# Where ScalarE casts a slot's probabilities among the evictions of the projections (cross attention of a perceiver block)

## The chip, the cores and the metric

The kernel runs on one core of a Trainium2 chip. The metric is the device time of one execution in microseconds (us). Engines are named TensorE (PE in the profile, PEld for its weight loads), VectorE (DVE), ScalarE (ACT), GpSimd (POOL) and SyncE (SP), which here issues the DMAs.

## The reference

Two perceiver layers work on 16 batches of 64 queries of width 512, against a context of 1601 rows of width 256. The change is in the first part of layer 0, a cross attention with 16 heads:

```python
qh = (q @ Wq + bq).reshape(B, LQ, 16, 32).transpose(0, 2, 1, 3)   # q = layernorm(x), (16, 64, 512)
kh = (k @ Wk + bk).reshape(B, LKV, 16, 32).transpose(0, 2, 1, 3)  # k = v = ctx_512, (16, 1601, 256)
vh = (v @ Wv + bv).reshape(B, LKV, 16, 32).transpose(0, 2, 1, 3)
scores = jnp.einsum('bhqd,bhkd->bhqk', qh, kh) * scale
attn = jax.nn.softmax(scores, axis=-1)
out = jnp.einsum('bhqk,bhkd->bhqd', attn, vh)
x = x + out.transpose(0, 2, 1, 3).reshape(B, LQ, 512) @ Wo + bo
...
```

After it come a state-space mixer, a block-sparse feed-forward, and in layer 1 a cross attention, a causal attention and a quantized feed-forward.

## The kernel before

`cross0_batches` computes the attention of layer 0 for all 16 batches. Its unit of work is a pair of heads of one batch: 64 queries of two heads fill the 128 partitions, 1604 keys (four quarters of 401, 400, 400 and 400, with padding) the free dimension. Every operand goes as a high and a low bf16 part, so that each product takes three matmuls.

A batch has 8 slots, p = 0 to 7, one for each pair (`batch_plan`). While the pairs of batch b are attended, the keys and values of batch b + 1 are projected. These 29 projection groups (`PROJ`: K groups of 128 columns of keys' features by 400 keys, V groups of 128 keys by 512 features) are cut over the slots as 4, 4, 3, 4, 3, 4, 3, 4 (`CUTS`). In one slot:

- TensorE does the scores of pair p (`scores_of`, L557), which wait for the exp of the pair before, since there is one set of score banks; then the slot's projection groups (`project`, L540), each into one of three PSUM banks (`ring`), which wait until the low part of the group three before has been taken out (`ring_free`); then the products of the pair two slots back (`products`, L573). In slot 2 of every batch but the first comes `folded` (L585, L592), which gathers the output of the batch before in one more bank of the ring: the group called `out`.
- VectorE does the maximum of the scores (L740), the sum of an earlier product (`summed`, L720), then for each projection group the low part (`project_lo`, L704 for K and L710 for V), which needs the high part; of the slot's second group it does the high part too (`vector`, L692, L696). For `out` it multiplies into `catT` (L751). Last in the slot is the reciprocal of the row sum (`inverse`, L716).
- ScalarE does the high parts of the other groups (`project_hi`, L618 for K and L622 for V), the exp of the scores (`exps`, L629, behind it the read of the row sum), and the cast of the probabilities to bf16 (`high`, L647), and for `out` a copy (L669) with a bias after it in the next slot (`biased`, L637).
- POOL makes the low part of the probabilities (L516) when ScalarE's cast is done, and splits the context of the next batches in two (L482, L489). SyncE then issues the two transposing DMAs of the pair (L456, L458), which `products` needs two slots later.

Each engine takes its instructions in the order in which they are written. ScalarE's order in a slot is set by `todo = [exps, high]` and the counter `seen`, which counts all groups of the slot, VectorE's second among them: at the second group (`seen == EXP_AFTER`, with `EXP_AFTER = 1`) comes `exps`; at an `out` the next of `todo`; what is left of `todo` after the last group comes at the end. So in a slot of four projection groups ScalarE did: high part 0, exp, high part 2, high part 3, cast. In a slot of three: high part 0, exp, high part 2, cast. In slot 2 with `out`: high part 0, exp, high part 2, cast, copy of `out`. Batch 15 projects nothing; its slot 2 has `out` as its only group, and there ScalarE did: exp, copy of `out`, cast. A last plan (b = 16) has no pairs and an empty `todo`.

Of the kernel before, what the change touches and what calls it, by code (L numbers as in the profile page):

```python
# [35 lines left out]
def turned(c):  # L36

    return c * NROW // 4
# [278 lines left out]
EXP_AFTER = 1  # L317
# [28 lines left out]
def ring_events(b, p):  # L346

    g = RING_BASE[b] + sum(1 for s in PLANS[b][:p] for e in s if e[0] != "pv")
    groups = 0
    for e in PLANS[b][p]:  # L350
        if e[0] == "pv":
            yield e, None, False
        else:
            yield e, g, groups == EXP_AFTER and b < B
            g += 1
            groups += 1
# [7 lines left out]
def cross0_batches(k, ident, qT, wk, wv, bk, catT, bvT, wo):  # L364
    nc, d = k.nc, k.d
    with ExitStack() as ctx:
# [244 lines left out]
        @block.scalar  # L611
        def _(act):
            def project_hi(n, par, g):
                kind, c, m = PROJ[n]
                act.wait_ge(ring_full, g + 1)
                if kind == "K":
                    n0, w = QW * c, QUARTERS[c][1]
                    nc.scalar.activation(kT[:, par, 0, m, n0:n0 + w], ring[g % RING][:, 0:w], ACT.Identity,  # L618
                                         bias=bk[:, KD * turned(c) + m:KD * turned(c) + m + 1]).then_inc(hi_done, 1)
                else:  # L620
                    kw = PTILES[m][1]
                    nc.scalar.copy(v[0:kw, par, m, :, 0, :],  # L622
                                   ring[g % RING][0:kw, :].rearrange("p (h d) -> p h d", h=H)).then_inc(hi_done, 1)

            def exps(g):
                act.wait_ge(max_done, g + 1)
                if g >= 2:
                    act.wait_ge(pl_done, g - 1)
                nc.scalar.activation(prob[:, g % 2, :].rearrange("p (c n) -> p c n", n=QW), scores, ACT.Exp,  # L629
                                     bias=nmax[:, g % 2:g % 2 + 1],  # L630
                                     accum_out=rsum[:, g % NINV:g % NINV + 1]).then_inc(exp_done, 1)

            def biased(b, g):
                act.wait_ge(ring_free, g + 1)
                for n in range(4):
                    tile = catT[:, n, L * b:L * b + L]
                    nc.scalar.activation(tile, tile, ACT.Identity, bias=bvT[:, n:n + 1])  # L637

            shifted = []

            def high(g):
                act.wait_ge(exp_done, g + 1)
                if g >= 2:
                    act.wait_ge(th_in[g % 2], 16 * (g // 2))
                elif g == 0:
                    act.wait_ge(set_ph, 4)
                nc.scalar.copy(ph[:, g % 2, 0, 0:NKP], prob[:, g % 2, :]).then_inc(ph_done, 1)  # L647

            for n in range(NPROJ):
                project_hi(n, 0, n)  # L650
            for b, plan in enumerate(PLANS):
                for p in range(len(plan)):
                    pair = NPAIR * b + p
                    while shifted:
                        biased(*shifted.pop())
                    todo = [exps, high] if b < B else []
                    seen = 0
                    for e, g, vector in ring_events(b, p):
                        if g is None:
                            continue  # L660
                        if seen == EXP_AFTER and todo:
                            todo.pop(0)(pair)
                        elif e[0] == "out" and todo:
                            todo.pop(0)(pair)
                        seen += 1
                        if e[0] == "out":
                            act.wait_ge(hi_done, g)
                            act.wait_ge(ring_full, g + 1)
                            nc.scalar.copy(shares, ring[g % RING][:, 4 * L:8 * L]).then_inc(hi_done, 1)  # L669
                            shifted.append((e[1], g))  # L670
                            continue
                        if vector:
                            continue
                        act.wait_ge(hi_done, g)
                        project_hi(e[1], 1 - b % 2, g)
                    for do in todo:
                        do(pair)
            biased(*shifted.pop())
# [1751 lines left out]
```

## Time and profile before

| | |
|---|---|
| median of 3 runs | 1827.65 us (1824.86 to 1828.46) |
| the profiled execution | 1828.46 us, its span 1826.7 us |
| TensorE busy | 1605.7 us, 88% of the span |
| VectorE busy | 1173.5 us, 64% |
| ScalarE busy | 914.9 us, 50% |
| POOL busy | 803.4 us, 44% |

The span is what the profiler recorded between the first and the last instruction; the execution's own time is 1.8 us longer. Ends of matmuls are modelled, so that a busy TensorE is not one at its peak. A row of a timeline gives the start, the duration, and in brackets the idle time of the engine before it and what ended it; a row may merge several instructions (x2).

### The profile page before, as it was taken

The page shows a single profiled execution, that of the slowest core. Times are in us where ns is not written, and L with a number is a line of the kernel's source. Part 1 is how long each engine was busy: PE and PEld are TensorE (multiplying, and loading weights), DVE is VectorE, ACT ScalarE, POOL GpSimd, SP SyncE. Part 2 cuts the span into 40 slices and gives each one's busy share as a digit, 9 for nine tenths or more (in the row PEclk, how much of TensorE's full clock was granted, in tenths as well). Part 3 has the DMA queues.
Part 4 walks back from the last instruction along what each step waited for, and adds up shares of the span by engine and source line. Part 5 has one row for each costly group of instructions (what it writes and reads, how often), then busy time and mean ns, then how long its engine had stood idle before and what let it go on. Part 6 is the DMA issues. An engine that isn't in the chain of part 4 may idle for free. (4 is left out here: it accounts for less than half of the span.)

```text
span 1826.7 us, 34146 instructions
## 1 busy us (share of the span) xinstructions
PE 1605.7 (88%) x13913; PEld 834.3 (46%) x14024; DVE 1173.5 (64%) x1983; ACT 914.9 (50%) x1261; POOL 803.4 (44%) x402
## 2 busy tenths in 40 slices
PE   4799999999999999984889899899889989699349
PEld 2345555555555555543446453354334444344124
DVE  4478888888888888873455467788312221626881
ACT  1178778877887878774173133311112222228750
POOL 2258888888888878864008424422000000003310
PEclk9899999999999999995899889999899999799769
DMA  3469999999999999998317532243829942000001
GB/s 112 116 134 190 189 198 188 190 192 193 193 193 194 194 190 194 189 168 145 106 39 229 186 142 64 73 139 112 339 88 391 390 184 91 0 1 1 0 1 47
DMA packets 517544, 273.31 MB, mean 150 GB/s; under 512 B 443777, under 2 KB 495489, under 8 KB 514321
## 3 DMA queue, kind: packets, MB, share of 16 engines
q1 hardware_dynamic: 517392, 271.18, 61.7%
q8 instruction: 108, 1.77, 0.4%
q14 instruction: 44, 0.35, 0.1%
HBM read 138.74 MB, written 22.54 MB: 88 GB/s over the span
## 5 line engine op out<-in xcount | busy, mean ns | idle before, releaser
L516 POOL TENSOR_TENSOR x<-x_prob,x 128x1604 bf16<-128x1604 f32 x128 | 413.8, 3232 | 162.0 <-ACT x L647 162.0
L740 DVE TENSOR_REDUCE x_negmax<-x_score 128x1 f32<-128x1604 f32 x128 | 233.7, 1826 | 22.7 <-PE x_score L557 12.6
L540 PE MATMUL x_ring<-x_ctx_hi,wk_split 128*128 128x400 bf16 (+1 forms) x1024 | 218.3, 335 | 9.5 <-POOL x_ctx_lo L489 9.3
L629 ACT ACTIVATE x_prob<-x_score,x_negmax 128x1604 f32<-128x1604 f32 x128 | 204.8, 1600 | 23.6 <-DVE x_negmax L740 18.8
L540 PE MATMUL x_ring<-wv_split,x_ctx_hi 128*128 128x512 bf16 (+1 forms) x770 | 200.3, 379 | 9.7 <-issue 7.0
L647 ACT CAST x<-x_prob 128x1604 bf16<-128x1604 f32 x128 | 195.2, 1525 | 0.2
L704 DVE SCALAR_TENSOR_TENSOR x_kT<-x_ring,bk,x_kT 128x400 bf16<-128x400 f32 (+1 forms) x256 | 162.3, 634 | 37.6 <-ACT x_kT L618 29.9
L710 DVE TENSOR_TENSOR x_v<-x_ring,x_v 128x512 bf16<-128x512 f32 (+1 forms) x208 | 143.7, 691 | 52.5 <-ACT x_v L622 49.7
L618 ACT ACTIVATE x_kT<-x_ring,bk 128x400 bf16<-128x400 f32 (+1 forms) x196 | 116.1, 592 | 83.4 <-PE x_ring L540 82.7
L573 PE MATMUL x_pv<-x_pT,x_v 128*64 128x128 bf16 (+1 forms) x3328 | 123.2, 227 | 29.5 <-DMA x_pT<-x 20.4
L540 PEld LDWEIGHTS x_ring<-x_ctx_hi,wk_split 128*128 128x128 bf16 x1024 | 94.2, 97 | 98.0 <-issue 20.7
L573 PEld LDWEIGHTS x_pv<-x_pT,x_v 128*64 128x64 bf16 (+1 forms) x3328 | 102.0, 113 | 79.5 <-issue 61.4
L622 ACT CAST x_v<-x_ring 128x512 bf16<-128x512 f32 (+1 forms) x148 | 86.5, 585 | 97.4 <-PE x_ring L540 97.4
L2107 PE MATMUL g_bank<-g_x_split,g_w 128*128 128x512 bf16 x564 | 126.3, 385 | 8.3 <-DVE g_x_split L2206 7.8
L540 PE MATMUL x_ring<-x_ctx_lo,wk_split 128*128 128x400 bf16 (+1 forms) x512 | 129.3, 334 | 0.0
L2073 POOL MEMSET g_round<- 128x1 f32 x1 | 0.1, 99 | 289.0 <-POOLq L1771 289.0
L540 PEld LDWEIGHTS x_ring<-wv_split,x_ctx_hi 128*128 128x128 bf16 (+1 forms) x832 | 77.4, 99 | 102.2 <-DVE x_kT L704 9.6
L540 PE MATMUL x_ring<-wv_split,x_ctx_lo 128*128 128x512 bf16 (+1 forms) x415 | 123.5, 379 | 0.1
L489 POOL TENSOR_TENSOR x_ctx_lo<-x_stage,x_ctx_hi 128x802 bf16<-128x802 f32 (+1 forms) x64 | 106.3, 1662 | 15.8 <-DVE x_ctx_hi L685 14.5
L2117 PE MATMUL g_bank<-g_wd,g_w 128*128 128x512 bf16 x282 | 63.9, 387 | 52.4 <-DVE g_w L2290 52.1
L557 PE MATMUL x_score<-x_kT,x_q_rows 32*64 32x400 bf16 (+1 forms) x3072 | 94.8, 346 | 1.7 <-ACT x_prob L629 1.7
L482 POOL TENSOR_TENSOR x_ctx_hi<-x_stage,x_zero 128x800 bf16<-128x800 f32 (+1 forms) x60 | 91.3, 1521 | 7.7 <-PE x_ring L540 6.9
(317 smaller groups left out, 2541.5 us busy)
## 6 DMA issues: line engine op xcount, KB each, us to landing
y_ctx<-in_ctx SPq DMA_DIRECT2D x16, 1664.0 KB, 10.4
y_ctxT<-in_ctxT SPq DMA_DIRECT2D x16, 1601.0 KB, 13.9
x_stage<-in_ctxT SPq DMA_DIRECT2D x48, 400.0 KB, 4.3
x_q_rows<-q_rows SPq DMA_DIRECT2D x64, 128.0 KB, 3.4
m_xT<-in_L_ffn_w SPq DMA_DIRECT2D x16, 512.0 KB, 4.5
ffn_w_parts<-m_xT SPq DMA_DIRECT2D x32, 256.0 KB, 2.6
x_stage<-in_ctxT SPq DMA_DIRECT2D x16, 401.0 KB, 4.7
x_pT<-x SPq DMA_TRANSPOSE x256, 4.4
```

Of the source, the lines that this page charges most:

```text
L489: pool.tensor_tensor(clo[:, :, at], stage[:, c % 2, :, 0:n], chi[:, :, at], ALU.subtract).then_inc(clo_done, 1)
L516: pool.tensor_tensor(ph[:, g % 2, 1, 0:NKP], prob[:, g % 2, :], ph[:, g % 2, 0, 0:NKP], ALU.subtract).then_inc(pl_done, 1)
L540: last = pe.matmul(out_, lhs, rhs, start=(i == 0), stop=(i == len(steps) - 1))
L557: last = pe.matmul(score[L * u:L * u + L, 512 * c:512 * c + w], qp[rows, par, a, hq, p // 2, :], kT[rows, par, hk, p // 2, QW * c:QW * c + w],
L573: last = pe.matmul(pv[L * h:L * h + L, 0:2 * L], v[0:kw, vpar, t, 2 * pp + h, :, :].rearrange("p s d -> p (s d)"), pT[0:kw, u, :, t, L * h ...
L618: nc.scalar.activation(kT[:, par, 0, m, n0:n0 + w], ring[g % RING][:, 0:w], ACT.Identity, bias=bk[:, KD * turned(c) + m:KD * turned(c) + m ...
L629: nc.scalar.activation(prob[:, g % 2, :].rearrange("p (c n) -> p c n", n=QW), scores, ACT.Exp, bias=nmax[:, g % 2:g % 2 + 1], accum_out=rs ...
L647: nc.scalar.copy(ph[:, g % 2, 0, 0:NKP], prob[:, g % 2, :]).then_inc(ph_done, 1)
L704: dve.scalar_tensor_tensor(kT[:, par, 1, m, n0:n0 + w], ring[g % RING][:, 0:w], bk[:, KD * turned(c) + m:KD * turned(c) + m + 1], kT[:, pa ...
L710: dve.tensor_tensor(v[0:kw, par, m, :, 1, :], ring[g % RING][0:kw, :].rearrange("p (h d) -> p h d", h=H), v[0:kw, par, m, :, 0, :], ALU.su ...
L740: dve.tensor_reduce(nmax[:, pair % 2:pair % 2 + 1], scores, mybir.AxisListType.XY, ALU.max, negate=True).then_inc(max_done, 1)
L2107: last = pe.matmul(banks[2 + n % NB_G][:], wt[:, hw, j, m * P:(m + 1) * P], xs[:, hx, j, 512 * c:512 * c + 512], start=(i == 0 and j == 0) ...
```

## The change

In slots with at least four groups, the second entry of `todo` is taken at the fourth group, whatever that is, and an `out` no longer takes one by itself.

```diff
--- before.py
+++ after.py
@@ -660,7 +660,7 @@
                             continue
                         if seen == EXP_AFTER and todo:
                             todo.pop(0)(pair)
-                        elif e[0] == "out" and todo:
+                        elif seen == EXP_AFTER + 2 and todo:
                             todo.pop(0)(pair)
                         seen += 1
                         if e[0] == "out":
```

## Rows read from the trace of the kernel before

**Rows 1.** The page's strips: the span in 40 slices, busy share in tenths.

```profile
PE   4799999999999999984889899899889989699349
PEclk9899999999999999995899889999899999799769
```

**Rows 2.** Busy time by engine in a stretch of 47 us, with clock and DMA.

```profile
406.00:453.00 47.00, 46.36 (x610) 25.29 (x618) 40.53 (x63) 37.69 (x51) 38.26 (x17) 1.00 1.03 193
```

**Rows 3.** The waits, 124 to 812 us: total, times, longest.

```profile
POOL x L516 <- ACT x L647: 129.8, 116, 2.5
...
PE x_pv L573 <- DMA x_pT<-x: 1.6, 4, 0.6
```

**Rows 4.** Timeline of ScalarE, slots 2 to 5 of a batch: start, duration.

```profile
405.29 1.53 ACT L647 CAST x<-x_prob 128x1604 bf16<-128x1604 f32 x1
406.72 0.37 ACT L669 COPY x<-x_ring 128x256 f32<-128x256 f32 x1
...
409.38 1.60 ACT L629 ACTIVATE x_prob<-x_score,x_negmax 128x1604 f32<-128x1604 f32 x1 [0.25 <-DVE x_negmax L740]
...
416.98 0.58 ACT L622 CAST x_v<-x_ring 128x512 bf16<-128x512 f32 x1 [0.41 <-PE x_ring L540]
...
420.32 1.60 ACT L629 ACTIVATE x_prob<-x_score,x_negmax 128x1604 f32<-128x1604 f32 x1
...
421.91 0.59 ACT L618 ACTIVATE x_kT<-x_ring,bk 128x400 bf16<-128x400 f32 x1
422.68 0.60 ACT L618 ACTIVATE x_kT<-x_ring,bk 128x400 bf16<-128x400 f32 x1 [0.18 <-PE x_ring L540]
423.17 1.52 ACT L647 CAST x<-x_prob 128x1604 bf16<-128x1604 f32 x1
...
453.72 0.38 ACT L669 COPY x<-x_ring 128x256 f32<-128x256 f32 x1
```

**Rows 5.** Timeline of VectorE, slots 2 to 5 of the same batch.

```profile
407.47 0.15 DVE L716 RECIPROCAL x_rowinv<-x_rowsum 128x1 f32<-128x1 f32 x1
407.54 1.81 DVE L740 TENSOR_REDUCE x_negmax<-x_score 128x1 f32<-128x1604 f32 x1
...
412.97 1.83 DVE L740 TENSOR_REDUCE x_negmax<-x_score 128x1 f32<-128x1604 f32 x1
...
418.21 0.15 DVE L716 RECIPROCAL x_rowinv<-x_rowsum 128x1 f32<-128x1 f32 x1
...
418.46 1.83 DVE L740 TENSOR_REDUCE x_negmax<-x_score 128x1 f32<-128x1604 f32 x1
...
423.86 0.15 DVE L716 RECIPROCAL x_rowinv<-x_rowsum 128x1 f32<-128x1 f32 x1
...
424.17 1.83 DVE L740 TENSOR_REDUCE x_negmax<-x_score 128x1 f32<-128x1604 f32 x1 [0.16 <-PE x_score L557]
```

**Rows 6.** Timeline of TensorE, slots 5 and 6.

```profile
417.67 0.72 PE L557 MATMUL x_score<-x_kT,x_q_rows 32*64 32x401 bf16 x24
...
422.53 0.92 PE L573 MATMUL x_pv<-x_pT,x_v 128*64 128x128 bf16 x26
...
423.38 0.72 PE L557 MATMUL x_score<-x_kT,x_q_rows 32*64 32x401 bf16 x24
```

**Rows 7.** Timeline of batch 15, slot 2.

```profile
826.39 1.60 ACT L629 ACTIVATE x_prob<-x_score,x_negmax 128x1604 f32<-128x1604 f32 x1 [2.62 <-DVE x_negmax L740]
...
827.32 1.60 PE L573 MATMUL x_pv<-x_pT,x_v 128*64 128x128 bf16 x26 [2.88 <-DMA x_pT<-x]
...
830.72 0.83 PE L557 MATMUL x_score<-x_kT,x_q_rows 32*64 32x401 bf16 x24
830.91 0.37 ACT L669 COPY x<-x_ring 128x256 f32<-128x256 f32 x1 [2.83 <-PE x_ring L592]
831.18 1.53 ACT L647 CAST x<-x_prob 128x1604 bf16<-128x1604 f32 x1
```

**Rows 8.** Busy time by engine in batch 15; the number after POOL's is the clock.

```profile
824.00:830.00 6.00, 3.12 (x58) 1.95 (x46) 2.03 (x2) 1.69 (x2) 3.07 (x1) 0.50 1.01 172
```

## The prediction

> **What bounds the kernel now.** I read the strips of the page first [rows 1]. From slice 3 to slice 17 TensorE stands at 9 tenths or more at full clock. That is the stage the diff touches: 128 head pairs of layer 0's cross attention, about 108 us to 870 us. Its steady part repeats: the copy of L669, once a batch, starts at 406.72 and at 453.72 us [rows 4], so a batch takes 47.0 us, and I cut the stage into stretches of that length [rows 2]. In the one shown TensorE is busy 46.4 of 47.0 us at clock 1.00, the other engines 38 to 41. The longest waits of this part belong to engines that wait for TensorE or for one another; TensorE itself waits 1.6 us for the transposes, in four places between 124 and 812 us [rows 3]. So TensorE alone sets the pace, and the other engines have slack on average. The question is whether the slack is where the change needs it.
>
> For that I laid the timelines of ScalarE, VectorE and TensorE side by side, over slots 3 to 5 of one batch [rows 4 to 6]. The reader is to see one loop in them. VectorE's max of slot p (L740) releases ScalarE's exp (L629), ScalarE goes on in its written order, VectorE's last low part (L704 or L710) needs ScalarE's last high part, and VectorE runs the next max only after that low part and the reciprocal. This loop is nearly as long as TensorE's slot.
>
> **What the change does.** It adds and removes no instruction. In the 75 slots that have four projection groups (0, 1, 3, 5, 7 of batches 0 to 14) `high` (L647, the cast of prob) now comes before the high part of the fourth group instead of behind it. Slots 4 and 6 have three groups and slot 2 has its `out` fourth, where `high` was taken already: no change. In batch 15, slot 2, `out` is the first group; before it took `exps`, now it takes nothing, so `exps` goes behind the wait for `out`.
>
> What gets earlier is the cast, by one high part, 0.6 us [rows 4]. Its readers are POOL's low part and the transposes, and TensorE waits for the latter 1.6 us in all [rows 3]. Most gain possible here: 1.6 us.
>
> What gets later is the fourth high part, by the cast's pitch of 1.43 us (405.29 to 406.72) [rows 4]. Behind it on VectorE's queue stand the fourth low part, the reciprocal and the next max; ScalarE's next exp waits for that max, and TensorE's next scores but one wait for that exp. Nothing else covers the 1.43 us, because VectorE has no later work it may take first.
>
> The loop, from the start of one max to the start of the next, with the steps when nobody waits for TensorE:
> - max to exp 1.84 (407.54 to 409.38) [rows 4, 5]
> - exp to the third high part 1.59 (420.32 to 421.91) [rows 4]
> - high part to cast 0.49 (422.68 to 423.17); cast to the next instruction 1.43 [rows 4]
> - last high part to the reciprocal 1.18 for K (422.68 to 423.86), 1.23 for V (416.98 to 418.21) [rows 4, 5]
> - reciprocal to max 0.07 (407.47 to 407.54) [rows 5]
>
> Four K groups after the change: 1.84 + 1.59 + 0.49 + 1.43 + 1.18 + 0.07 = 6.60 us. Before, the cast was not in the loop: one more high part, 0.6, stood for the 0.49 + 1.43, so 5.28, under TensorE's slot (from scores to scores a K slot takes 417.67 to 423.38, 5.71) [rows 6]; a slot of three V groups takes 5.49 from max to max (412.97 to 418.46) [rows 5]. Four V groups: 1.84 + 1.59 + 0.49 + 1.43 + 1.23 + 0.07 = 6.65, and I add an estimated 0.2, since TensorE is ahead by less there and ScalarE would wait for its third group: 6.85. Three V groups: 1.84 + 1.59 + 1.23 + 0.07 = 4.73. Slot 2 with `out`: 1.84 + 1.59 + 0.49 + 1.43, and from the copy to the next max 0.82 (406.72 to 407.54): 6.17 [rows 4, 5].
>
> A batch is 4 x 6.60 + 6.85 + 2 x 4.73 + 6.17 = 48.9 us against 47.0. The short slots can be that short, as TensorE is ahead by then: in a K slot the fourth group only needs the slot's first low part, and the next scores come 4.9 us after the max already now (418.46 to 423.38) [rows 5, 6]; they take 0.72 more, so they are there after 5.7, against a loop of 6.60, and TensorE enters the next slot 0.9 ahead. In a three-group slot behind it the next scores then wait for the exp alone, which is over 3.6 us after the max (1.84, and 1.6 and 0.2 for the exp and its sum); with 0.8 for the scores that is 4.4, under 4.73. POOL, with 38.3 busy of 47.0 [rows 2] and waiting 129.8 us for the cast [rows 3], holds up nobody.
>
> So 1.9 us for each batch, 0 to 14. Batch 0 has no `out`, which shortens its slot 2 under either bound by about the same (5.49 and 4.73 there), and I count it like the others: 15 x 1.9 = 28.
>
> In batch 15, slot 2, exp began at 826.39, the copy of `out` at 830.91, the cast at 831.18 [rows 7]. Now exp begins at about 831.2 and the cast 1.7 later, at 832.9: 1.8 late. The next scores (830.72) wait for that exp until 832.95: 2.2 late. Both paths lead to the end of the stage, where there is no slack in batch 15. I take 2.0.
>
> Total 30 us. The profiled execution took 1828.46 (span 1826.7), so 1858.5; against the median of the runs, 1827.65, 1857.7. I say 1858. All stages behind this one only shift.
>
> Bounds. The dearest reading of the handoffs has each K slot at 6.9, by the reciprocal-to-max step of 0.31 that the trace shows in such a slot (423.86 to 424.17) [rows 5] though TensorE may be its cause there: 0.3 more in four slots, 3.1 a batch in all, 47 + 2 = +49; with another 0.1 us at each new handoff about +58. The cheapest: 0.1 less in each of the eight slots, about what neighbouring rows of one engine overlap (422.68 + 0.60 against 423.17) [rows 4]: 1.1 a batch, 17 + 2 = +19, so +20.
>
> **A clock that could fall.** TensorE would now wait in every slot, some 0.9 us in a K slot, where it was never idle. In batch 15, with waits of 2 to 3 us per slot and 3.1 of 6 us busy, the granted clock is 0.50, the 1.2 GHz level [rows 8]; at 46.4 of 47 busy it is 1.00, 2.4 GHz [rows 2]. At 46.4 of 48.9 busy I expect it to stay at 1.00, near the second row. The Trainium skill, TensorE: Matmul & The Clock Gate, section "A second HAM failure mode: psum-queue depth-cycling", says that short idle times between groups of matmuls that rotate through PSUM banks can already make the clock swing between its levels; by that page the sum would be higher, as the rival below has it. No row here shows such a swing in a stretch this busy.
>
> **The rivals.**
> - VectorE's slack absorbs most (+10). VectorE is idle 47.0 - 40.5 = 6.5 us a batch [rows 2]; five waits of 1.43 are 7.15, so only 0.65 a batch would be left: 10 us, 1838. Against it: the idle time lies in slots 2, 4 and 6 and in front of high parts that the loop needs anyway; and an engine that takes its queue in order can't move its work there unless TensorE is ahead, which I have counted.
> - No change. The fourth low part would need 1.43 us of slack before the next max; the loop says 5.71 - 5.28 = 0.4. 1828.
> - Faster, by a mechanism of its own: the earlier cast brings POOL and the transposes forward, and TensorE's waits of 1.6 us for them and a share of its 0.6 us of idle time per batch vanish. At best 15 x 0.6 = 9, likelier 2: 1826. It decides only from the point where the fourth high part has over 1.43 us of slack, and it has 0.4.
> - The clock falls. At half clock the 26 products take 1.60 against 0.92 [rows 6, 7], 1.7 times as long; a batch would be 47 x 1.7 = 80. If it held in one batch of ten: 1.5 x 31 = +47, beside the 30: 1905.
> - That the diff does nothing is excluded for 75 slots: the counter reaches 3 at the fourth group in each.
>
> **How the numbers follow.** The loop as worked out (+20 to +58): 0.75. Absorbed in the main (+5 to +20): 0.10. Within 0.2% (3.7 us, what a measurement of this kernel can tell from no change): 0.05. Faster: 0.04. Clock or another larger loss: 0.06. The time is that of the first case, 1858. The range takes that case and the upper half of the second, 1840 to 1886: about 0.8. Slower by over 0.2%: 0.75 + 0.10 + 0.06 = 0.91; same 0.05; faster 0.04.
>
> **What would show it.** The period between copies of `out` (L669) 48.9 instead of 47.0; the wait of VectorE for ScalarE's fourth high part (L704 and L710) at 1.4 to 2 us in four-group slots; VectorE's next max later than the scores are ready by about 1 us; TensorE waiting for VectorE's low parts and for the exp; POOL's waits for the cast no shorter in sum. Max to max 6.6 in K slots and 4.7 in slots 4 and 6. I am wrong if the period stays at 47.0, if slots 4 and 6 stay at 5.5 (then the loss is larger, about 3.4 a batch), or if the clock strip shows less than 9 in slices 3 to 17.

## The result and the profile after

The changed kernel takes 1855.6 us (median of 4 runs, 1854.12 to 1860.37), the kernel before 1827.11 (4 runs): a ratio of 1.0157, 95% interval 1.014 to 1.0174. That is 28.5 us slower, where 30 were forecast. The profiled execution took 1855.92 us, its span is 1854.2, 27.5 more than before.

The strips of the page after, which answer to [rows 1], and one batch cut by the same marks as before, from copy of `out` to copy of `out`, which answers to [rows 2]:

```profile
PE   4799999999999999995789999899789989699449
PEclk9899999999999999996789979999899999799769
```

```profile
419.26:468.05 48.79, 46.98 (x607) 24.98 (x610) 39.34 (x62) 37.25 (x51) 38.20 (x16) 1.00 0.97 180
```

At a resolution of a tenth nothing has changed in slices 3 to 17: TensorE still looks as if it set the pace, at full clock. The period tells otherwise. It was 47.0 us and is 48.79; TensorE's idle time in it, the period less the busy time, went from 0.6 to 1.8 us. So 1.2 of the 1.8 us stand as idle time and 0.6 as busy time (46.36 to 46.98), though the change adds no matmul: the ends of matmuls are modelled, and a short wait can hide between two of them.

The waits after, 130 to 838 us (total, times, longest), which answer to [rows 3]:

```profile
POOL x L516 <- ACT x L647: 142.2, 82, 3.4
DVE x_kT L704 <- ACT x_kT L618: 90.7, 116, 1.3
ACT x_prob L629 <- DVE x_negmax L740: 84.8, 115, 1.3
...
PE x_ring L540 <- DVE x_kT L704: 15.5, 28, 0.7
```

Before, from 124 to 812 us, the two waits of the loop were:

```profile
DVE x_kT L704 <- ACT x_kT L618: 17.2, 59, 0.4
...
ACT x_prob L629 <- DVE x_negmax L740: 3.9, 16, 0.3
```

The loop of the prediction can be read from the second and third row after: VectorE waits for ScalarE's high part, ScalarE's exp waits for VectorE's max. The fourth is part of the loss as TensorE sees it; before, it was 2.1 us. POOL, whose cast comes earlier within its slot, waits 142 us for casts where it waited 130.

ScalarE after, from the copy of `out` in slot 2 over slots 4 and 5 to the next copy, which answers to [rows 4]:

```profile
419.26 0.38 ACT L669 COPY x<-x_ring 128x256 f32<-128x256 f32 x1
...
433.23 1.60 ACT L629 ACTIVATE x_prob<-x_score,x_negmax 128x1604 f32<-128x1604 f32 x1 [0.44 <-DVE x_negmax L740]
...
434.81 0.59 ACT L618 ACTIVATE x_kT<-x_ring,bk 128x400 bf16<-128x400 f32 x1
435.29 1.53 ACT L647 CAST x<-x_prob 128x1604 bf16<-128x1604 f32 x1
436.71 0.61 ACT L618 ACTIVATE x_kT<-x_ring,bk 128x400 bf16<-128x400 f32 x1
...
468.05 0.38 ACT L669 COPY x<-x_ring 128x256 f32<-128x256 f32 x1
```

VectorE after, all maxima of that batch from slot 4 on, and the fourth low part of slot 5, which answer to [rows 5]:

```profile
426.67 1.81 DVE L740 TENSOR_REDUCE x_negmax<-x_score 128x1 f32<-128x1604 f32 x1
...
431.38 1.81 DVE L740 TENSOR_REDUCE x_negmax<-x_score 128x1 f32<-128x1604 f32 x1
...
437.35 0.64 DVE L704 SCALAR_TENSOR_TENSOR x_kT<-x_ring,bk,x_kT 128x400 bf16<-128x400 f32 x1 [1.28 <-ACT x_kT L618]
437.90 0.15 DVE L716 RECIPROCAL x_rowinv<-x_rowsum 128x1 f32<-128x1 f32 x1
437.97 1.81 DVE L740 TENSOR_REDUCE x_negmax<-x_score 128x1 f32<-128x1604 f32 x1
...
442.69 1.81 DVE L740 TENSOR_REDUCE x_negmax<-x_score 128x1 f32<-128x1604 f32 x1
...
449.56 1.80 DVE L740 TENSOR_REDUCE x_negmax<-x_score 128x1 f32<-128x1604 f32 x1
...
456.14 1.81 DVE L740 TENSOR_REDUCE x_negmax<-x_score 128x1 f32<-128x1604 f32 x1
...
462.72 1.81 DVE L740 TENSOR_REDUCE x_negmax<-x_score 128x1 f32<-128x1604 f32 x1
...
468.88 1.81 DVE L740 TENSOR_REDUCE x_negmax<-x_score 128x1 f32<-128x1604 f32 x1
```

From max to max: slot 4 4.71, slot 5 6.59, slot 6 4.72, slot 7 6.87, slots 0 and 1 6.58 each, slot 2 6.16. Worked out were 4.73, 6.60, 4.73, 6.85, 6.60 and 6.17. Slot 3 of this batch took 6.59 from max to max. In slot 5 the third low part begins at 435.44 and is done at 436.08, and VectorE then stands for 1.28 us until the high part that was put behind the cast (436.71) is there; 0.07 us after the start of the reciprocal the max begins.

TensorE after, the fourth group of slot 1 between two rounds of scores, which answers to [rows 6]:

```profile
454.14 0.71 PE L557 MATMUL x_score<-x_kT,x_q_rows 32*64 32x401 bf16 x24
...
458.75 0.86 PE L540 MATMUL x_ring<-x_ctx_hi,wk_split 128*128 128x400 bf16 x4 [0.73 <-DVE x_kT L704]
...
460.72 0.71 PE L557 MATMUL x_score<-x_kT,x_q_rows 32*64 32x401 bf16 x24
```

This is where TensorE loses time: the fourth group needs the bank of the slot's first group, whose low part comes behind the late max. From scores to scores this slot takes 6.58 us where it took 5.68. The same measure for the other slots of a batch shows where the rest of the 1.8 us is lost: 0.55 in slot 3 (6.22 against 5.67), 0.1 each in slots 0, 4 and 6, and nothing in slots 2, 5 and 7.

Batch 15 after (first max, slot 2, slot 3, last copy), which answers to [rows 7]:

```profile
840.11 1.80 DVE L740 TENSOR_REDUCE x_negmax<-x_score 128x1 f32<-128x1604 f32 x1
...
849.39 1.83 DVE L740 TENSOR_REDUCE x_negmax<-x_score 128x1 f32<-128x1604 f32 x1 [1.17 <-PE x_score L557]
...
856.23 0.37 ACT L669 COPY x<-x_ring 128x256 f32<-128x256 f32 x1 [6.64 <-PE x_ring L592]
856.50 1.60 ACT L629 ACTIVATE x_prob<-x_score,x_negmax 128x1604 f32<-128x1604 f32 x1
...
896.34 0.37 ACT L669 COPY x<-x_ring 128x256 f32<-128x256 f32 x1 [11.37 <-PE x_ring L592]
```

Before, the first max of batch 15 began at 813.76 and the last copy at 869.12. So 26.35 us of the loss are there when batch 15 begins, and batch 15 adds 56.23 - 55.36 = 0.9. The stages behind it add 0.3.

### The profile page after: what moved, and what is told of

Read it like the earlier page. It is cut to its first block and busy times, and to the rows that moved or that the text cites. A ratio compares the mean times of both kernels' runs of the same rounds, so it can differ in the third digit from the quotient of the medians.

```text
span 1854.2 us, 34146 instructions
## 1 busy us (share of the span) xinstructions
PE 1614.7 (87%) x13913; PEld 830.4 (45%) x14024; DVE 1156.2 (62%) x1983; ACT 908.5 (49%) x1261; POOL 802.5 (43%) x402
## 5 line engine op out<-in xcount | busy, mean ns | idle before, releaser
L540 PEld LDWEIGHTS x_ring<-x_ctx_hi,wk_split 128*128 128x128 bf16 x1024 | 89.7, 97 | 126.1 <-DVE x_kT L704 38.0
```

The source lines that it names most:

```text
L540: last = pe.matmul(out_, lhs, rhs, start=(i == 0), stop=(i == len(steps) - 1))
```

## Experiments

**1. Only slots 3 and 5.** Each long slot is followed by a short one.

```diff
-                        elif seen == EXP_AFTER + 2 and todo:
+                        elif (e[0] == "out" or (seen == EXP_AFTER + 2 and p in (3, 5))) and todo:
```

> Cast ahead of the fourth high part only in slots 3 and 5 of each batch; slots 7, 0, 1 and all of batch 15 as before. A, the loop with a lead: a K slot's loop is 6.60 us from max to max, but a slot of three V groups (4.73) follows each and gives the lateness back before TensorE has run out of work. Walked through slots 3 to 7, TensorE loses about 0.2 us a batch: +3 us in all (1830). B, a price per slot: each moved cast costs the same, so 2 of 5 of the steady loss of 26 us: +10 to +11 us (1838).

Measured: 1831.22 us against 1828.68, ratio 1.0021 (1.0008 to 1.0034): +2.5 us by the medians. VectorE's maxima of slots 3 to 7:

```profile
407.12 1.81 DVE L740 TENSOR_REDUCE x_negmax<-x_score 128x1 f32<-128x1604 f32 x1
...
413.70 1.81 DVE L740 TENSOR_REDUCE x_negmax<-x_score 128x1 f32<-128x1604 f32 x1
...
418.42 1.81 DVE L740 TENSOR_REDUCE x_negmax<-x_score 128x1 f32<-128x1604 f32 x1
...
425.01 1.81 DVE L740 TENSOR_REDUCE x_negmax<-x_score 128x1 f32<-128x1604 f32 x1
...
429.73 1.81 DVE L740 TENSOR_REDUCE x_negmax<-x_score 128x1 f32<-128x1604 f32 x1
```

The two long slots cost the full 6.58 and 6.59, and the short ones behind them took 4.72 and 4.72 where they took 5.5: from slot 3 to slot 7 22.61 us against 22.11 (407.54 to 429.65 before). Of these 0.5 us slot 7 gives back over 0.3 (6.43 against 6.79 us from max to max), so that an undisturbed batch takes 47.14 us against 46.98: 0.16 a batch, 2.4 in all. The price per moved cast, +10 us or 0.55%, lies above the interval.

**2. Only slots 7, 0 and 1.** Three long slots in a row.

```diff
-                        elif seen == EXP_AFTER + 2 and todo:
+                        elif (e[0] == "out" or (seen == EXP_AFTER + 2 and p in (7, 0, 1))) and todo:
```

> The complement: cast ahead of the fourth high part only in slots 7, 0 and 1 (three long slots in a row), slots 3, 5 and batch 15 as before. A, the loop with a lead: the lateness adds up over the three slots, TensorE loses 0.2, 0.9 and 0.6 us in slots 0, 1 and 3: 1.7 us a batch, +25 us (1852), nearly all of the change's loss. B, a price per slot: 3 of 5 of 26 us, +16 us (1843).

Measured: 1851.86 us against 1828.68, ratio 1.012 (1.010 to 1.014): +23.2. The maxima of slots 7, 0, 1, 2 and 3:

```profile
440.89 1.83 DVE L740 TENSOR_REDUCE x_negmax<-x_score 128x1 f32<-128x1604 f32 x1
...
448.11 1.80 DVE L740 TENSOR_REDUCE x_negmax<-x_score 128x1 f32<-128x1604 f32 x1
...
454.70 1.81 DVE L740 TENSOR_REDUCE x_negmax<-x_score 128x1 f32<-128x1604 f32 x1
...
461.28 1.81 DVE L740 TENSOR_REDUCE x_negmax<-x_score 128x1 f32<-128x1604 f32 x1
...
467.43 1.81 DVE L740 TENSOR_REDUCE x_negmax<-x_score 128x1 f32<-128x1604 f32 x1
```

By expectation A TensorE was to lose 0.2, 0.9 and 0.6 us in slots 0, 1 and 3; from scores to scores the trace has 0.12, 0.91 and 0.56 more than before. Three of the five slots carry over four fifths of the loss, and the other two next to nothing. The loss is not a sum over slots but what a run of long slots uses up beyond the lead that TensorE's earlier work and a short slot give.

**3. The early cast, with the fourth high part on VectorE.** The cast keeps its early place, in all 75 slots; only what VectorE waits for is moved out from behind it.

```diff
-            yield e, g, groups == EXP_AFTER and b < B
+            yield e, g, groups in (EXP_AFTER, EXP_AFTER + 2) and b < B
```

> The changed kernel with one thing more: VectorE instead of ScalarE does the high part of the fourth projection group too. The cast stays early, but nothing that VectorE needs is behind it any more. A, the loop: max to max in a K slot is 1.84 + 1.59 + 0.62 to the third low part, then one high and two low steps of VectorE, 5.95 us; a batch of loops is 46.2 us, under TensorE's 47.0. The time goes back to that of the kernel before but for what batch 15 costs and about 0.1 us a batch: +1 to +4 us (1829 to 1832). C, the early cast itself costs (POOL and the transposes collide with other work of the slot): the loss stays, +20 us or more; the added load on VectorE (5 x 0.6 us a batch) would only raise it.

Measured: 1831.39 us against 1828.68, ratio 1.0014 (1.0004 to 1.0025): +2.7. The loss of 28.5 is gone but for that. To see whether the rest is batch 15's, the same was run with batch 15 as before:

```diff
-                        elif seen == EXP_AFTER + 2 and todo:
+                        elif (e[0] == "out" or seen == EXP_AFTER + 2) and todo:
```

> The early cast in all 75 slots, with VectorE doing the fourth high part, and batch 15 as in the kernel before. A, the loop: nothing of the steady loss is left and nothing of batch 15's: within 0.1% of the kernel before (the other run of this idea had its batch 15 begin 0.4 us before that of the kernel before). C, the early cast has a cost of its own that the loop does not hold: +2 us or more stay.

Measured: 1828.32 us against 1828.21, ratio 0.9998 (0.9985 to 1.0011): no difference. VectorE in slot 3 of this kernel:

```profile
407.74 1.81 DVE L740 TENSOR_REDUCE x_negmax<-x_score 128x1 f32<-128x1604 f32 x1
...
412.34 0.63 DVE L692 TENSOR_SCALAR x_kT<-x_ring,bk 128x400 bf16<-128x400 f32 x1
...
413.62 1.81 DVE L740 TENSOR_REDUCE x_negmax<-x_score 128x1 f32<-128x1604 f32 x1
```

5.88 us from max to max, where 5.95 were worked out, with VectorE doing 0.63 us more work per slot than in the changed kernel. So the early cast and VectorE's added work together cost nothing that can be measured, and bring nothing: the loss lay in what the cast stood in front of. The added work with the cast late was not run, so that a small gain of the one and a small cost of the other, both within the interval of about 0.1%, are not told apart.

**4. The cast one place further forward**, behind the exp, in every slot that projects.

```diff
-                        elif seen == EXP_AFTER + 2 and todo:
+                        elif seen == EXP_AFTER + 1 and todo:
```

> The cast goes one place further forward, to the third group, in every slot that projects: right behind the exp, ahead of the third and the fourth high part. A, the loop: three-group slots and the slot with the output's group become 6.16 us from max to max, K slots 6.72, the slot of four V groups 6.8; a batch 52.2 against 47.1 us, +76 us in all (about 1904), and slots 4 and 6 at 6.16 in the trace instead of 5.5. B, a price per high part that a cast passes: 75 passings cost 26 us, here about 195, +69 us (1896), spread so that slots 4 and 6 grow by 0.35 each only.

Measured: 1928.46 us against 1828.68, ratio 1.0545 (1.0525 to 1.0565): +99.8, more than either expectation. ScalarE in slots 2 and 3, then VectorE in slots 2 to 5:

```profile
444.32 1.60 ACT L629 ACTIVATE x_prob<-x_score,x_negmax 128x1604 f32<-128x1604 f32 x1 [1.34 <-DVE x_negmax L740]
...
446.04 1.53 ACT L647 CAST x<-x_prob 128x1604 bf16<-128x1604 f32 x1
```

```profile
442.48 1.81 DVE L740 TENSOR_REDUCE x_negmax<-x_score 128x1 f32<-128x1604 f32 x1
...
449.10 1.81 DVE L740 TENSOR_REDUCE x_negmax<-x_score 128x1 f32<-128x1604 f32 x1
...
455.96 1.81 DVE L740 TENSOR_REDUCE x_negmax<-x_score 128x1 f32<-128x1604 f32 x1
...
462.25 1.81 DVE L740 TENSOR_REDUCE x_negmax<-x_score 128x1 f32<-128x1604 f32 x1
```

Slot 2 takes 6.62, slot 3 6.86, slot 4 6.29 us, against 6.16, 6.72 and 6.16 worked out. That slot 4 went from 5.5 to 6.29 and not to 5.85 is the loop's sign. Two of its terms were too small. The cast comes 1.72 us behind the exp (444.32 to 446.04), not 1.59: it waits for the exp to be done (`exp_done`) and reads what the exp writes, while the high part that the 1.59 was read from does neither. And in slot 2 the last low part now comes behind the cast too, with the product for `out` behind it on VectorE; with the 0.13 that makes its slot 0.46 longer than worked out. Eight times 0.13 and, in slot 2, the 0.33 left of its 0.46 are 1.4 us a batch, 21 in all, which with the 76 expected makes 97. The last 3 us are not accounted for.

**5. Batch 15 alone.**

```diff
-                        elif e[0] == "out" and todo:
+                        elif e[0] == "out" and b < B - 1 and todo:
```

> The kernel before with only what the change does in batch 15: its slot 2 no longer takes the exp at the output's group, which stays in front of it on ScalarE. A, as predicted: from the first max of batch 15 to the last copy of the output 55.3 us becomes 57.1 to 57.5, +2 us in all (0.1%, within what the measurement tells from nothing). D, the products of slot 2 come no later and TensorE's waits for transposes later in the batch take up the rest: +0.8 as in the changed kernel's trace.

Measured: 1832.5 us against 1829.16, ratio 1.0023 (1.0006 to 1.004): +3.3, and by the interval +1.1 to +7.3. That holds the 2 us of A and leaves out the 0.8 of D by a little only. The trace tells them apart more clearly: VectorE's first max of batch 15, ScalarE in its slot 2 and at the end.

```profile
812.69 1.83 DVE L740 TENSOR_REDUCE x_negmax<-x_score 128x1 f32<-128x1604 f32 x1
...
829.43 0.37 ACT L669 COPY x<-x_ring 128x256 f32<-128x256 f32 x1 [6.71 <-PE x_ring L592]
829.69 1.60 ACT L629 ACTIVATE x_prob<-x_score,x_negmax 128x1604 f32<-128x1604 f32 x1
...
869.64 0.37 ACT L669 COPY x<-x_ring 128x256 f32<-128x256 f32 x1 [11.49 <-PE x_ring L592]
```

From the first max to the last copy 56.95 us against 55.36: +1.6. That is a little under A's 57.1 to 57.5, nearer to the 2.0 of the prediction than to the 0.9 of the changed kernel. Here the first two slots of batch 15 took 10.76 us (812.69 to 823.45), as before (10.77); in the changed kernel they took 9.28 (840.11 to 849.39).

**6. TensorE's order in batch 15**, on the kernel before. Experiment 5 had shown the end of the stage to be a chain of waits, with products that wait for transposes in front of scores whose exp is long done; in the kernel before, the products of slots 1, 2 and 4 wait 3.11, 2.88 and 3.60 us for them.

```diff
+            held = []
             for b, plan in enumerate(PLANS):
                 for p in range(len(plan)):
                     if b < B:
                         scores_of(b, p)
+                    while held:
+                        products(held.pop())
                     for e, g, _ in ring_events(b, p):
                         if e[0] == "proj":
                             project(e[1], b + 1, g)
+                        elif e[0] == "pv" and b == B - 1:
+                            held.append(e[1])
                         elif e[0] == "pv":
                             products(e[1])
```

> The kernel before, with TensorE's order changed in batch 15 alone: the products of the pair two slots back come behind the next slot's scores. There TensorE now waits up to 3.6 us for transposes while the exp that the next scores need is done. A, scores before products: from max to max 4.9 us in every slot but the second, where slots 1, 2 and 4 took 5.9, 7.2 and 6.4: the stage ends 3 to 5 us earlier, 1823 to 1825 (0.2%). E, the end hangs on the transposes of the last pair, which the products release later: no gain, or +1 us.

Measured: 1822.87 us against 1828.21, ratio 0.997 (0.9959 to 0.9981): 5.3 us faster than the kernel before, and by the medians 1.8% faster than the changed one. TensorE in slots 4 and 5 of batch 15, and the last products:

```profile
830.46 1.23 PE L557 MATMUL x_score<-x_kT,x_q_rows 32*64 32x401 bf16 x24 [2.16 <-ACT x_prob L634]
831.62 1.60 PE L573 MATMUL x_pv<-x_pT,x_v 128*64 128x128 bf16 x26
835.37 1.23 PE L557 MATMUL x_score<-x_kT,x_q_rows 32*64 32x401 bf16 x24 [2.15 <-ACT x_prob L634]
...
858.83 1.60 PE L573 MATMUL x_pv<-x_pT,x_v 128*64 128x128 bf16 x26 [3.07 <-DMA x_pT<-x]
```

Scores now follow each other every 4.91 us from slot 3 on, and the products behind them find their transposes landed; only the last ones still wait for them. This kernel is not a mend of the change but the place where this stage had something to give: where TensorE did wait.

## Why the prediction was right

- What bounds the kernel: TensorE before, and a loop through three engines' orders that was close beneath it. Shown by the period (47.0 to 48.79, forecast 48.9) and by each slot's length within 0.02 us of the one worked out.
- The loop's terms: each but one was read from a row of the kernel before in which that step did not wait for TensorE, and their sums held. The one estimate, 0.2 us in slot 7 for ScalarE's wait for its third group, came out as 0.23: the third high part begins 1.82 us behind the exp there (444.53 to 446.35) and not 1.59. What the cast adds is its pitch of 1.43 us; VectorE's wait for it was forecast at 1.4 to 2 us and is 1.28, since the high part it waits for would itself have been 0.1 to 0.2 away.
- Slots 4 and 6 give back what they can (4.71 and 4.72). Without that the loss would have been 3.4 us a batch; experiments 1 and 2 show the giving back by itself, 2.5 us for two slots that each have a short one behind, 23.2 for three in a row.
- What did not hold: "TensorE would now wait in every slot, some 0.9 us in a K slot". It loses 0.90 us in slot 1 and 0.55 in slot 3, about 0.1 in slot 0 and nothing in slot 5. Its lead takes up the rest, and the sum was not touched, since it goes by the loop. TensorE's wait for the exp, named as a sign, hardly shows either: 5.3 us in all, at its weight loads.
- Absorbed by VectorE's slack (+10): fell. VectorE is idle 9.5 us of a period of 48.79 now and was 6.5 of 47.0; its share of idle time told nothing of whether it could be late at the fourth group.
- Faster: fell. Experiment 3 with batch 15 kept has the earlier cast without the wait and is not faster (0.9998), with 0.6 us more work for VectorE in each long slot.
- The clock: stayed at 1.00 all through the steady part, as the row near it said, with waits of TensorE for VectorE's low parts of up to 0.7 us. What the Trainium skill, TensorE: Matmul & The Clock Gate, section "A second HAM failure mode: psum-queue depth-cycling", tells of another kernel, that frequent short idle times between groups of matmuls which cycle through PSUM banks make the clock swing, did not come true here: with 46.98 of 48.79 us busy the trace shows no swing.
- Batch 15: a term that was mis-sized. 2.0 us were forecast, alone it costs 1.6, and in the changed kernel 0.9. The step took the kernel before's beginning of the batch as given. In the changed kernel slots 0 and 1 are 1.5 us shorter together: 0.5 in slot 0, whose following scores ran at full clock (0.72 us against 1.23), and 0.95 in slot 1 (844.48 to 849.39, before 818.67 to 824.53), where TensorE's wait for transposes in front of the scores is gone. Slot 2 gives nearly all of it back: it takes 10.16 us, 8.78 in experiment 5, 7.20 before. There the products, which wait for transposes, come 0.7 us later behind the max than in experiment 5, and at half clock (the scores 1.23 us against 0.72) the rest takes 0.7 longer. What is left of the difference stands in slot 4, 5.57 us against 6.07 (6.36 before).
- Whether the earlier cast brings something in batch 15: the cast of slot 7 of batch 14 begins 2.7 us before batch 15's first max (837.39 to 840.11) where it was 1.0 (812.77 to 813.76). Experiment 2 and the second kernel of experiment 3 have such an early cast with batch 15 as before. From first max to last copy they take 55.14 and 55.07 us, the kernel before 55.36 and experiment 1, with that cast late, 55.76. So it brings a few tenths of a us at most, and that is no more than two kernels with the late cast differ by.
- The steady part was put at 28 and came to 26.35 by the trace. Batches 1 to 14 take 48.8 us after, as forecast 48.9, but before they average 47.16 and not the 47.0 of the one that was read: 1.66 us each, 23.2 together, instead of 1.9. Batch 0, counted like the others, lost 2.9 (45.18 to 48.05): its slot 2 had taken 4.72 us before, not 5.49, and it took 4.72 after. The last 0.2 are there before its first max. So the total of 28.5, so near to 30, rests on a sum in which batch 0 was too low by 1.0, and batches 1 to 14 (by 3) and batch 15 (by 1) too high.

## What to carry to other kernels

Where engines take their queues in order, look for the loop that runs through them (here max, exp, high part, low part, max) and add up its steps beside the bounding engine's slot: what counts is the distance between the two sums, 0.4 us here, not the idle share of any engine. A move of work on an engine with half its time idle costs nothing only if nothing that the loop needs is put behind it, or if that distance, with what short slots give back, takes up the delay. Slots of different length pass the lateness on or give it back, so walk a whole period before multiplying one slot's loss.

## What was not expected

- A cast that waits for the exp and reads its output comes 1.72 us after the exp's start, an instruction that does neither 1.59 (experiment 4; which of the two makes the 0.13 no run shows; the same 1.72 stands in batch 15 of every kernel, 856.50 to 858.22 in the changed one).
- The granted clock fell one slot later in batch 15, from 1.00 (2.4 GHz) to 0.50 (1.2 GHz): the scores of its slot 1 took 0.72 us in the changed kernel and 1.23 in the kernel before. Between the scores of slots 0 and 1 TensorE did 26 products in both and waited 2.57 and 0.60 us in the changed kernel, 2.15 and 0.60 before. The longer wait thus goes with the later fall; why is open.
